# Second graph layer: its projection as seven block products of half size, and its weights fetched one phase earlier

## What was changed

The second projection takes tiles in five pairs. The 2048 input features are split in two halves and so are the 768 output columns, which makes of each pair a two by two block product; it is computed by seven products of 8 matmuls in place of eight, with sums and differences of the blocks made by VectorE (Winograd's form). Each half of the columns has 386 now, with two attention columns in the left half and two spare ones in the right. The first round does five products for every pair and sends two of the sums (S and the last sum) to DRAM; the second round loads them again and does the two others. The loads of W2 are issued during the first head of the first aggregation, into a buffer that is now allocated there. The experts' bias is made two tiles at a time, by matmuls on different groups of 32 rows, and VectorE adds it straight from PSUM; ScalarE and GpSimd no longer take part. The third and fourth expert's weights are loaded after the first gather. The blocks of all phases end without the drain of GpSimd. The removed lines of the functions shown above are left out here.

```diff
     def clear(self):
         self.nc.clear_and_free_semaphores(self.sems)
         self.sems = []
-        with self.nc.Block():
+        with self.nc.Block(no_gpsimd_drain=True):
...
                 for t in range(NT):
                     sp.wait_ge(w_ready, hd * NT + (t + 1))
                     rows_dma(sp, cnt[t % 2], c_dram[t, :, :].rearrange("p (t d) -> p t d", d=P), c_loaded[t % 2])
+                    if first and t % 2 == 1 and t // 2 < KF // 4:
+                        load_second_weights(sp, t // 2, W2, w2, w2_loaded)
             heads(sp, body)
+        @block.gpsimd
+        def _(pool):
+            pool.memset(w2[:, :, D + 2:D + 4], 0.0).then_inc(ext_ready, 1)
+            pool.tensor_copy(w2[:, :, D // 2:D // 2 + 2], wa2[:]).then_inc(ext_ready, 1)
...
+def load_second_weights(eng, c, W2, w, w_loaded):
+    KC, HW = 4, D // 2
+    for j in range(2):
+        eng.dma_start(w[:, c * KC:(c + 1) * KC, j * (HW + 2):j * (HW + 2) + HW],
+                      W2[c * KC * 128:(c + 1) * KC * 128, j * HW:(j + 1) * HW].rearrange("(k p) n -> p k n", p=128)
+                      ).then_inc(w_loaded, 16)
+def gat2_project_phase(nc, cx, w, w_loaded, ext_ready, h1T_dram, s_dram, mask_dram, ident, h2, al2T_dram, m2T_dram,
+                       x1_dram, x1_all, x1, x_loaded, rows_t, rows_loaded):
+    KH, HT, HW = KF // 2, NT // 2, D // 2
     W = HW + 2
...
+    PART = KH * P
+    in_loaded = [cx.sem(f"gat2p_in{b}") for b in range(2)]
+    s_loaded = [cx.sem(f"gat2p_s{k}") for k in range(4)]
+    s1_ready, s2_ready, s3_ready, s4_ready, s1_kept, s4_kept, t_ready, sum_step = (
         cx.sem("gat2p_" + s) for s in
...
+        ("s1_ready", "s2_ready", "s3_ready", "s4_ready", "s1_kept", "s4_kept", "t_ready", "sum_step"))
+    x_done, x_kept, p2_done, p4_done, p5_done, p3_done, c11, c21, c22, c12 = (
+        cx.sem("gat2p_" + s) for s in
+        ("x_done", "x_kept", "p2_done", "p4_done", "p5_done", "p3_done", "c11_added", "c21_added", "c22_added",
+         "c12_added"))
+    turned, copied, stored = (cx.sem("gat2p_" + s) for s in ("turned", "copied", "stored"))
     row_loaded, mask_loaded, maxed, m_ready, m_turned, m_copied, m_stored = (
         cx.sem("gat2m_" + s) for s in
         ("row_loaded", "mask_loaded", "maxed", "m_ready", "m_turned", "m_copied", "m_stored"))
     dve_step = cx.sem("gat2m_step")
...
     with ExitStack() as st:
         junk = sb(nc, st, "gat2p_junk", [P, N])
...
+        alT, mT = junk[0:2, :], junk[0:1, :]
+        pair = [sb(nc, st, f"gat2p_hT{b}", [128, 2, KF * P]) for b in range(2)]
+        T1 = sb(nc, st, "gat2p_W1", [128, KH, W])
+        flat = x1_all[:].rearrange("p t d -> p (t d)")
+        T2, T4 = (flat[:, i * KH * W:(i + 1) * KH * W].rearrange("p (k n) -> p k n", n=W) for i in range(2))
+        S = flat[:, 2 * KH * W:2 * KH * W + PART]
         mask = sb(nc, st, "gat2p_mask", [P, NT, N], BF16)
         row = sb(nc, st, "gat2p_row", [128, N])
         big = sb(nc, st, "gat2p_big", [P, NT])
         m = sb(nc, st, "gat2p_m", [P, NT])
...
+        X = [pb(nc, st, f"gat2p_X{b}", [P, 512]) for b in range(2)]
+        Y2, Y4 = (pb(nc, st, f"gat2p_Y{i}", [P, 512]) for i in (2, 4))
         T = [pb(nc, st, f"gat2p_T{j}", [2, 4, P]) for j in range(3)]
         width = [4, 4, 2]
...
+        B = lambda i, j: w[:, i * KH:(i + 1) * KH, j * W:(j + 1) * W]
+        A = lambda n, i, j: pair[n % 2][:, i, j * PART:(j + 1) * PART]
+        kept = lambda n: pair[1 - n % 4 // 2][:, n % 2, :]
+        C = lambda n, i, j: h2[:, 2 * n + i, j * W:(j + 1) * W]
+        al2 = h2[:, :, HW:W]
+        block = st.enter_context(nc.Block(no_gpsimd_drain=True))
         @block.sync
         def _(sp):
...
+            def load_pair(n):
+                for i in range(2):
+                    sp.dma_start(pair[n % 2][:, i, :], h1T_dram[2 * n + i, :, :]).then_inc(in_loaded[n % 2], 16)
+            def load_mask(t):
+                rows_dma(sp, mask[:, t, :], mask_dram[t, :, :], mask_loaded)
+            def load_sums(n):
+                sp.wait_ge(s1_kept, 16 * (n + 1))
+                sp.wait_ge(s4_kept, 16 * (n + 1))
+                sp.dma_start(kept(n), s_dram[n, :, :]).then_inc(s_loaded[n % 4], 16)
+            load_pair(0)
+            load_pair(1)
+            for n in range(2, HT):
+                sp.wait_ge(x_done, 3 * (n - 1))
+                sp.wait_ge(s4_kept, 16 * (n - 1))
+                load_pair(n)
+                for t in range(4 * (n - 2), min(4 * (n - 1), NT)):
+                    load_mask(t)
+            sp.wait_ge(x_done, 3 * (HT - 1))
+            sp.wait_ge(s4_kept, 16 * (HT - 1))
+            load_sums(0)
+            load_sums(1)
+            sp.wait_ge(x_done, 3 * HT)
+            sp.wait_ge(s4_kept, 16 * HT)
+            load_sums(2)
+            load_sums(3)
+            for t in range(4):
+                rows_dma(sp, x1[:, t, :], x1_dram[t * P:(t + 1) * P, :], x_loaded)
+            sp.wait_ge(p3_done, 1)
+            load_sums(4)
+            for t in range(4, NT):
+                rows_dma(sp, x1[:, t, :], x1_dram[t * P:(t + 1) * P, :], x_loaded)
         @block.gpsimd
         def _(pool):
...
+            for n in range(HT):
+                pool.wait_ge(s1_ready, n + 1)
+                pool.dma_start(s_dram[n, :, 0:PART], S).then_inc(s1_kept, 16)
+                pool.wait_ge(s4_ready, n + 1)
+                pool.dma_start(s_dram[n, :, PART:2 * PART], A(n, 0, 1)).then_inc(s4_kept, 16)
         @block.vector
         def _(dve):
             step = Chain(dve, dve_step)
...
+            def row_sums(n):
+                dve.wait_ge(in_loaded[n % 2], 32 * (n // 2 + 1))
+                if n >= 1:
+                    dve.wait_ge(x_done, 3 * n - 1)
+                    dve.wait_ge(s4_ready, n)
+                dve.tensor_tensor(S, A(n, 1, 0), A(n, 1, 1), ALU.add).then_inc(s1_ready, 1)
+                dve.wait_ge(s1_ready, n + 1)
+                dve.tensor_tensor(A(n, 1, 0), A(n, 0, 0), A(n, 1, 0), ALU.subtract).then_inc(s3_ready, 1)
+            def row_sums_kept(n):
+                dve.wait_ge(s1_kept, 16 * (n + 1))
+                dve.tensor_tensor(S, S, A(n, 0, 0), ALU.subtract).then_inc(s2_ready, 1)
+            def last_sum(n):
+                dve.wait_ge(s2_ready, n + 1)
+                dve.wait_ge(p2_done, n + 1)
+                dve.tensor_tensor(A(n, 0, 1), A(n, 0, 1), S, ALU.subtract).then_inc(s4_ready, 1)
+            def tile_of(n, add, done, i, j, bank, old, kept_before):
+                dve.wait_ge(done, n + 1)
+                if kept_before:
+                    dve.wait_ge(x_kept, 3 * n + kept_before)
+                dve.tensor_tensor(C(n, i, j), bank[:, 0:W], old, ALU.add).then_inc(add, 1)
+            def largest(t):
+                if t >= 1:
+                    dve.wait_ge(maxed, t)
+                dve.tensor_tensor_reduce(out=junk[:], in0=row[0:P, :], in1=mask[:, t, :], scale=1.0, scalar=-3.0e38,
+                                         op0=ALU.subtract, op1=ALU.max, accum_out=big[:, t:t + 1]).then_inc(maxed, 1)
+            dve.wait_ge(ext_ready, 2)
+            dve.wait_ge(w_loaded, 128)
+            dve.tensor_tensor(T1[:], B(0, 1), B(0, 0), ALU.subtract).then_inc(t_ready, 1)
+            row_sums(0)
+            dve.wait_ge(t_ready, 1)
+            dve.tensor_tensor(T2, B(1, 1), T1[:], ALU.subtract).then_inc(t_ready, 1)
+            row_sums_kept(0)
+            dve.tensor_tensor(B(0, 1), B(1, 1), B(0, 1), ALU.subtract).then_inc(t_ready, 1)
+            dve.wait_ge(t_ready, 2)
+            dve.tensor_tensor(T4, B(1, 0), T2, ALU.subtract).then_inc(t_ready, 1)
+            for n in range(HT):
+                tile_of(n, c11, p2_done, 0, 0, Y2, C(n, 0, 0), 1)
+                last_sum(n)
+                if n + 1 < HT:
+                    row_sums(n + 1)
+                    row_sums_kept(n + 1)
+                tile_of(n, c21, p4_done, 1, 0, Y4, C(n, 1, 1), 3)
+            tile_of(0, c22, p5_done, 1, 1, X[0], C(0, 1, 1), 0)
             for j in range(3):
                 dve.wait_ge(turned, j + 1)
                 dve.tensor_copy(alT[:, 4 * j * P:(4 * j + width[j]) * P],
                                 T[j][:, 0:width[j], :].rearrange("p t d -> p (t d)")).then_inc(copied, 1)
+            tile_of(1, c22, p5_done, 1, 1, X[1], C(1, 1, 1), 0)
+            tile_of(0, c12, p3_done, 0, 1, X[0], C(0, 0, 1), 0)
             dve.wait_ge(row_loaded, 16)
             dve.wait_ge(mask_loaded, 32 * NT)
...
+            largest(0)
+            for n in range(1, HT - 1):
+                tile_of(n + 1, c22, p5_done, 1, 1, X[(n + 1) % 2], C(n + 1, 1, 1), 0)
+                for t in range(3 * n - 2, 3 * n + 1):
+                    largest(t)
+                if n == HT - 2:
+                    dve.wait_ge(maxed, NT)
+                    dve.wait_ge(c21, HT)
+                    step(dve.tensor_tensor(big[:], big[:], al2[:, :, 1], ALU.add))
```

(180 more changed lines are left out.)

202 lines of the change are left out of this document (37 added, 165 removed).

## What the kernel has to compute

```python
def layer(x, src, dst, W, a_src, a_dst, bias, concat):
    h = (x @ W).reshape(N, H, C)
    al_s, al_d = (h * a_src).sum(-1), (h * a_dst).sum(-1)
    e = leaky_relu(al_s[src] + al_d[dst], 0.2)
    ex = exp(e - segment_max(e, dst)[dst])
    alpha = ex / (segment_sum(ex, dst)[dst] + 1e-16)
    out = segment_sum(h[src] * alpha[:, :, None], dst)
    return (out.reshape(N, H * C) if concat else out.mean(axis=1)) + bias

xn = layernorm(x)
h1 = elu(layer(xn, ..., W1, ..., concat=True))        # 1250 x 2048, 4 heads of 512
g  = layer(h1, ..., W2, ..., concat=False)            # W2: 2048 x 768, one head
x  = x + g + mixer(xn)
z  = layernorm(x)
comb = two_level_top_k_gates(z)                       # 1250 x 32, 4 experts per node
y[:, e] = gelu(z @ We1[e] + b1[e]) @ We2[e] + b2[e]   # e of 32 experts
x = x + sum_e comb[:, e] * y[:, e, :]
```

## Where the time went without the edit

| | |
|---|---|
| measured time, median of 3 (lowest to highest) | 2188.36 us (2181.88 to 2188.73) |
| the profiled execution's own time | 2184.5 us |
| its span in the trace | 2182.7 us |
| TensorE (PE) busy with matmuls | 2053.4 us, 94% |
| VectorE (DVE) / ScalarE (ACT) / GpSimd (POOL) busy | 1159.5 / 454.5 / 201.5 us |
| matmul instructions | 10128 |
| matmuls of the second layer's projection (line 1467) | 208.9 us |
| matmuls of the first aggregation (line 1320) | 354.3 us |
| DMA traffic | 282.38 MB, mean 129 GB/s |

### Its profile

One profiled execution on the slowest core, in us unless ns is written; L12 is line 12 of the kernel. 1 busy time (PEld: TensorE's weight loads), 2 busy tenths in 40 slices (PEclk: granted clock), 3 DMA queues, 4 the chain that ended last, 5 costly groups with the idle time before them and its releaser, 6 DMA issues. The chain is left out here.

```text
span 2182.7 us, 33677 instructions
## 1 busy us (share of the span) xinstructions
PE 2053.4 (94%) x10128; PEld 1499.2 (69%) x10129; DVE 1159.5 (53%) x2617; ACT 454.5 (21%) x838; POOL 201.5 (9%) x188
## 2 busy tenths in 40 slices
PE   5999899999989996999999799979998999999997
PEld 3666566666648885888888655545655777777775
DVE  5766446673565652888888400326755333333343
ACT  2212211213002321222222100003332222222221
POOL 0000000000000000000000000001013323333232
PEclk9999999999999998999999899999996999999999
DMA  7000220002544422332433354432415888888654
GB/s 250 16 16 18 88 100 15 19 16 81 194 125 160 144 87 94 96 121 87 132 97 98 119 197 137 153 115 88 150 37 201 244 241 248 238 284 283 177 130 79
DMA packets 80957, 282.38 MB, mean 129 GB/s; under 512 B 11561, under 2 KB 32097, under 8 KB 71266
## 3 DMA queue, kind: packets, MB, share of 16 engines
q1 hardware_dynamic: 59858, 216.48, 29.6%
q0 software_dynamic: 14048, 51.06, 10.0%
q10 hardware_dynamic: 6960, 13.62, 1.8%
HBM read 222.26 MB, written 58.87 MB: 129 GB/s over the span
## 5 line engine op out<-in xcount | busy, mean ns | idle before, releaser
L1320 PE MATMUL gat_Z<-h,gat_wt 125*125 125x256 f32 (+1 forms) x1600 | 354.3, 380 | 17.9 <-DVE gat_wt L1236 17.9
L1320 PEld LDWEIGHTS gat_Z<-h,gat_wt 125*125 125x125 f32 x1600 | 297.3, 188 | 63.5 <-DVE gat_wt L1236 18.4
L732 PE MATMUL mix_G<-mix_w,xnT 128*125 128x384 f32 x720 | 243.5, 489 | 0.0
L1467 PE MATMUL gat2p_Y<-w_and_experts,gat2p_hT 128*125 128x386 f32 (+1 forms) x640 | 208.9, 488 | 11.0 <-DMA w_and_experts<-in_L_gnn_W 11.0
L732 PEld LDWEIGHTS mix_G<-mix_w,xnT 128*125 128x125 f32 x720 | 133.5, 189 | 85.4 <-issue 3.2
L1467 PEld LDWEIGHTS gat2p_Y<-w_and_experts,gat2p_hT 128*125 128x125 f32 x640 | 120.0, 188 | 98.6 <-issue 12.4
L1954 PE MATMUL gat_Z<-h,gat_wt 125*125 125x385 f32 (+1 forms) x400 | 135.2, 494 | 12.9 <-DVE gat_wt L1688 12.9
L2191 DVE TENSOR_SCALAR ex_idS<-ex_ids 128x1 int32 x52 | 8.0, 154 | 216.6 <-DMA out_rows<-ex_y,ex_idS 216.6
L1954 PEld LDWEIGHTS gat_Z<-h,gat_wt 125*125 125x125 f32 x400 | 74.5, 190 | 66.7 <-DVE gat_wt L1688 13.5
L639 DVE SCALAR_TENSOR_TENSOR mix_count_A<-count_ikey,count_off,keyT 128x512 f32 x120 | 90.2, 752 | 55.1 <-issue 46.9
L2279 PE MATMUL ex_PH<-ex_xT,w_and_experts 128*128 128x128 f32 x936 | 113.7, 282 | 1.5 <-issue 0.5
(11 more groups left out here) (330 smaller groups left out, 2815.1 us busy)
## 6 DMA issues: line engine op xcount, KB each, us to landing
w_and_experts<-in_L_ffn_W SPq DMA_DIRECT2D x32, 1152.0 KB
ex_w<-in_L_ffn_W SPq DMA_DIRECT2D x32, 1152.0 KB, 8.5
gat_cnt<-c_dram SPq DMA_DIRECT2D x50, 546.9 KB
gat2p_hT<-h1T_dram SPq DMA_DIRECT2D x20, 1000.0 KB, 5.0
h1T_dram<-gat_oT ACTq DMA_DIRECT2D x40, 250.0 KB
mix_w<-in_L_mix_qkv_w SPq DMA_DIRECT2D x6, 1152.0 KB, 12.7
ct_dram<-mix_count_out SPq DMA_DIRECT2D x40, 157.0 KB, 2.1
mix_w_slice<-in_L_gnn_W SPq DMA_DIRECT2D x6, 1024.0 KB, 12.1
```

Source lines behind the costliest of these rows:

```text
L732: last = pe.matmul(G[c][:], xnT[:, k, t * P:(t + 1) * P], w[:, k, c, :], start=(k == 0), stop=(k == KD - 1))
L1320: last = pe.matmul(Z[b][j][:], wt[b][:, s, :], h[0:P, bass.ds(hd, 1), s, j * HC:(j + 1) * HC + j], start=(s == 0), stop=(s == NT - 1))
L1467: last = pe.matmul(Y[b][j][:, 0:HW if j else W], hT[q % 2][:, k, :], w[:, k, cols], start=(k == 0), stop=(k == KF - 1))
```

## A guess before measuring

TensorE was taken to bound the kernel where the change acts. The terms -26 + 2 + 3 + 1.5 - 5 gave -24.5 us, so 2164 us, 8 times in 10 between 2151 and 2175.

## Timing with the edit

Change in run time: -1.5%.

The kernel takes 2155.37 us (median of 4, 2152.55 to 2157.98), against 2188.55 us before (median of 4, 2181.88 to 2189.15): a ratio of 0.9848 with a 95% interval of 0.9833 to 0.9863. That is 33.2 us less; the forecast was 2164 us, between 2151 and 2175.

What follows compares the result with a forecast made beforehand.

Steps and rivals of the forecast that it cites:

- the 5 us for the kernel's tail: Routing's end, expert phase and block ends: simpler bias, first gather without competing loads and no GpSimd drain save 5 us together.
- Forty matmuls at 0.657 us: Projection: seven products for eight leave 280 of 320 matmuls, 184 us, 26 us less, all on the path.
- waits for VectorE's sums: Projection: block additions run beside the first four products and stall TensorE at most 1 to 2 us.
- waits for banks of PSUM: Projection's second round: products wait for VectorE to empty their bank, three or four times, some 0.8 us each: 3 us.
- The wait of 11 us at the projection's start: Projection's start: weights are already there, but the first pair of row tiles is 2 MB, so the wait stays within 2 us.
- The 6.3 MB of weights: First aggregation: the weights move under it and make counts late by 0 to 3 us.
- The strongest rival: First aggregation: weights served ahead of counts, TensorE standing 39 us, about 2202 us; no own chance, slower overall 0.02.
- Bias: Routing's end, where TensorE idles 12.6 of 60 us: dropping hops over ScalarE and GpSimd gives part of 5 us.
- First gather: Expert phase: the first gather without competing loads gives part of the 5 us.
- Drain: Block ends: no GpSimd drain, where one boundary holds TensorE 5.7 us, gives part of the 5 us.

## Review

### Why the prediction held, and where its terms did not

The forecast was 2164 us, within 2151 to 2175; the kernel took 2155.37 us, 33.2 us less than the 2188.55 us before. Direction and range held, and the gain was 8.7 us larger than the 24.5 forecast. The step that failed is the 5 us for the kernel's tail, which measured 11.3 us stage by stage, and for other reasons than those given.

**The main cause is the 40 matmuls that are gone.** The projection lasts 189.5 us from its first to its last matmul where it lasted 210.2, so 20.7 of the 33.2 us. With this part of the change alone (seven products and the early fetch of their weights) the kernel took 2167.38 us against 2187.1 beside it, 19.7 us less, and its projection lasts 189.6 us. With eight products and the early fetch alone it took 2186.44 us (ratio 0.9993, 0.9973 to 1.0012), so the products are what pays.

- *Forty matmuls at 0.657 us are 26 us, less some 5 us of stalls and late sums: 21 us net.* Held: 20.7. Of the 5 us, 2 were to be waits for VectorE's sums, and there TensorE never waited: an addition over 3,088 columns takes 3.37 us and one over 1,000 columns 1.20 us, below the bounds of 4.5 and 1.5. The other 3 were to be waits for banks of PSUM, the memory that matmuls write, that are not yet emptied, and these came: 2.9 us in four waits, and 0.4 us more for the row maxima that are turned at the end. The last 2 us or so of the gap to 26 are not assigned.
- *The wait of 11 us at the projection's start stays.* Held: 11.3 us, and 15.5 us from the last matmul of the first aggregation to the first of the projection where it was 15.2. The fetch takes the weights out of this wait and the pair of row tiles, twice the size, comes in. With eight products and the fetch alone, where one row tile is awaited, the stretch was 12.6 us. In both kernels the awaited load is issued 7.4 us after the last aggregation matmul; the first matmul follows 5.2 us later with one tile and 8.1 us later with two. So the weights had never been worth 11 us there.
- *The 6.3 MB of weights cost the first aggregation 0 to 3 us.* The strongest rival, TensorE standing for all of that transfer, gave 2202 us. The first aggregation lasts 364.5 us where it lasted 364.0, with the fetch alone 364.0, and in the traces of kernels without the fetch up to 365.4, so no cost is to be seen. In its first 91 us, where the weights come, it moved 181 GB/s in place of 113.
- *The experts' bias without its hops over ScalarE and GpSimd, the first gather without competing loads, and blocks without GpSimd's drain give 5 us together.* This is the term that was mis-sized. In the traces it is 11.3 us: 8.1 us less from the last matmul of the second aggregation to the matmul with which the expert phase first looks up rows (the first find), 2.3 us more from there to the first multiplication with expert weights, 5.5 us less at the very end. Three sub-steps of it failed:
  - *Bias.* The hops were not what TensorE stood for: it waited 0.7 us for ScalarE's copies in the routing. The queue of bias matmuls was, and its length was not read. Seven of them stood between the last logits of the routing and its first count, 9.2 us in a row (1638.42 to 1647.67 us), at a granted clock of 0.50. With two tiles at a time on groups of 32 rows, and ahead of the last logits, they are off that path, and TensorE waits 5.2 us for VectorE's counts instead. With the new bias and the later loads of two experts alone the kernel took 2184.56 us against 2187.1 (ratio 0.9983, 0.9967 to 1.0), and its trace has the same 23.3 us to the first find where 31.4 stood. What the grouping, the order and the clock give of this was not measured one by one. The Trainium skill, page "TensorEngine Tiling (Array Packing)", section "Tiling Modes", says that different tiles of the array can load weights and multiply in parallel; the trace agrees, with starts 0.02 us apart in different groups of rows.
  - *First gather.* It was expected to gain from the delayed loads of two experts. It was not what TensorE waited for: the gathered rows are turned right behind the bias matmuls with the old bias and with the new. The head of the expert phase got longer, as each group of bias matmuls waits until VectorE has emptied the same two banks (2.9 us in three waits). The Trainium skill, page "TensorEngine Tiling (Array Packing)", section "Performance Considerations", warns that packing speeds up the multiplication and not the emptying of PSUM; the three waits agree.
  - *Drain.* It was thought to shorten boundaries such as the one that holds TensorE 5.7 us. That one is 5.7 us still, and with the drain alone taken out no boundary inside the kernel changed by more than 0.2 us. The gain is at the end: from the start of the last scatter to the end of the span 5.9 us where 11.4 stood, and 5.7 with the drain alone taken out, a kernel of 2182.54 us against 2187.1 (ratio 0.9974, 0.996 to 0.9988).

What stays open: by the medians the parts do not add up. Seven products alone gave 19.7 us, the new bias alone 2.5 and the missing drain alone 4.6, together 26.8 of the 33.2 us; 6.4 us are in none of them. The whole change is 13.5 us faster against its kernel before than seven products alone, where the traces put 11.3 us on the tail and the two single runs give 7.1. The executions of one kernel lie up to 16 us apart; the interval of seven products alone (0.9884 to 0.9937) is 12 us wide, and those of the two single runs reach 7 and 9 us less. So this may be scatter, or the parts may help each other; no run decides it.

The stages of the two profiled executions differ by 26.4 us, not by the 33.2 of the medians, for the profiled execution of the kernel before (2184.5 us) is below its median and that of the kernel after (2157.98 us) is the slowest of its four. The stretch up to the first aggregation is 7.3 us longer in the trace after; for a part the granted clock was lower there (0.84 between 250 and 300 us where it was 0.94 before). In the other five traces that stretch runs from 871.1 to 875.9 us, also in kernels whose code there is the same, so I read it as scatter and not as an effect; no run isolates it. The expert matmuls took 490.4 us before and 487.0 after; these are the highest and the lowest of the six traces, the other four lie between, and whether the change has a part in it is not shown.

### What to carry to other kernels

Where TensorE is busy without a gap, as here, removing whole matmuls pays nearly their full price (20.7 of 26 us), and sums on an idle VectorE cost nothing while it keeps ahead; count the matmuls, then list who empties which bank between two products. Fetching weights earlier pays only if they were what the wait ended on: look at when the awaited transfer is issued, and at what else has to land. At a phase's end read the timeline of the engine that is last, not the idle sum: here a queue of small matmuls at a low clock was worth more than all else in the tail (8.1 us against 5.5 for the drain), of which 2.3 us went back at the next phase's head.

### What had not been expected of the hardware

- The 32-row bias matmuls took 1.3 us each between 1638 and 1648 us, at a granted clock of 0.50 (1.2 GHz). The clock was 1.00 from 1629 to 1631 us, 0.76 from 1631 to 1633 and 0.50 from 1633 on; TensorE had paused 0.67 us before 1630.5 and 1.95 us before 1633.3. After the change the same shapes show 481 ns an instruction where 842 stood, as they run behind the aggregation with its clock still full (1.00 from 1613 to 1621 us).
- Ending a block without GpSimd's drain changed no boundary inside this kernel by more than 0.2 us and took 5.5 to 5.7 us off its end, where a scatter issued by GpSimd is the last thing under way.
- 6.3 MB more during the first head of the aggregation, which then moved 181 GB/s in place of 113 over 91 us, changed the length of the aggregation by 0.5 us at most.
